# Two aggregations over edges: operands of two VectorE comparisons and products placed in PSUM, and four gather buffers for two

**Profiler page.** One profiled execution on the slowest core, in us unless ns is written; L12 is line 12 of the kernel. 1 busy time (PEld: TensorE's weight loads), 2 busy tenths in 40 slices (PEclk: granted clock), 3 DMA queues, 4 the chain that ended last, 5 costly groups with the idle time before them and its releaser, 6 DMA issues. The chain is left out here.

```text
span 7339.8 us, 127765 instructions
## 1 busy us (share of the span) xinstructions
PE 5118.8 (70%) x36456; PEld 4895.9 (67%) x36457; DVE 3968.6 (54%) x7168; ACT 1309.2 (18%) x2487; POOL 5347.0 (73%) x5308
## 2 busy tenths in 40 slices
PE   3666666666667777777777776666666666658888
PEld 3666666666667777777777765666666666657777
DVE  4555555555555777777777764212111222139998
ACT  1000000000001000000000002222222222239997
POOL 2777777777764777777777773777777777778886
PEclk8555555555555555555555555555555555569999
DMA  2111111111111111111111111111121111123333
GB/s 52 25 25 25 25 25 25 25 25 25 25 23 33 24 24 25 25 24 24 25 24 24 25 22 52 57 57 56 55 57 56 57 57 55 56 67 107 106 106 87
DMA packets 315375, 314.47 MB, mean 43 GB/s; under 512 B 177112, under 2 KB 177370, under 8 KB 315142
## 3 DMA queue, kind: packets, MB, share of 16 engines
q0 software_dynamic: 150528, 155.24, 9.6%
q1 hardware_dynamic: 163510, 158.44, 8.1%
q10 hardware_dynamic: 1298, 0.30, 0.0%
HBM read 246.95 MB, written 66.68 MB: 43 GB/s over the span
## 5 line engine op out<-in xcount | busy, mean ns | idle before, releaser
L609 PE MATMUL agg_sums<-agg_rows,agg_one_hot 128*128 128x65 f32 x12544 | 2772.5, 419 | 1221.2 <-DMA agg_rows<-h_table,agg_index 679.6
L609 PEld LDWEIGHTS agg_sums<-agg_rows,agg_one_hot 128*128 128x128 f32 x12544 | 2705.6, 332 | 1299.2 <-issue 1042.7
L584 POOL DMA_INDIRECT agg_rows<-g_table,agg_index x1568 | 1613.6, 1029 | 588.3 <-issue 483.8
L974 POOL DMA_INDIRECT sorted_edges<-place_rows,place_index x1568 | 1519.2, 969 | 609.0 <-issue 486.0
L584 POOL DMA_INDIRECT agg_rows<-h_table,agg_index x1568 | 1539.6, 982 | 564.5 <-issue 505.3
L1108 DVE COPY place_rows<-src_f 128x8 f32 (+1 forms) x196 | 34.8, 177 | 1535.1 <-DMA sorted_edges<-place_rows,place_index 1534.3
L590 ACT CAST agg_index<-src_f 128x8 uint32 (+1 forms) x392 | 77.1, 197 | 4075.7 <-DVEq L694 4069.9
L679 DVE TENSOR_TENSOR acc<-acc,agg_sums 128x130 f32 x392 | 114.0, 291 | 1164.2 <-PE agg_sums L609 1164.2
L1004 PE MATMUL place_attr_ps<-ident,place_attr 128*128 128x128 f32 x784 | 212.0, 425 | 717.0 <-DVE place_hot L1073 706.2
L1014 PE MATMUL place_rows_ps<-edge_attr_w,place_attr_t 128*128 128x64 f32 x3136 | 705.2, 419 | 0.4 <-PE place_rows_ps L992 0.4
L1014 PEld LDWEIGHTS place_rows_ps<-edge_attr_w,place_attr_t 128*128 128x128 f32 x3136 | 688.6, 331 | 0.5 <-issue 0.5
(11 more groups left out here) (168 smaller groups left out, 5904.8 us busy)
## 6 DMA issues: line engine op xcount, KB each, us to landing
by_src_edges<-sorted_edges SPq DMA_DIRECT2D x293, 260.0 KB, 2.6
place_attr<-in_edge_attr SPq DMA_DIRECT2D x195, 256.0 KB
agg_rows<-h_table,agg_index POOLq DMA_INDIRECT x1568, 2.4
agg_rows<-g_table,agg_index POOLq DMA_INDIRECT x1568, 2.5
sorted_edges<-place_rows,place_index POOLq DMA_INDIRECT x1568
place_b_win<-b_table SPq DMA_DIRECT2D x196, 48.0 KB
b_table<-edge_in_rows SPq DMA_DIRECT2D x14, 336.0 KB, 2.7
h_table<-conv_in_rows SPq DMA_DIRECT2D x14, 224.0 KB, 2.4
```

The lines of the kernel that those rows point to most:

```text
L584: pool.indirect_dma_start(rows[:, h, t, 0:D], None, table, bass.IndirectOffsetOnAxis(ap=index[h][:, t:t + 1], axis=0)).then_inc(landed[h], 16)
L609: mm = pe.matmul(to[:, 0:D1], hot[:, t, :], rows[:, h, t, :], start=(t == 0), stop=(t == CH - 1), skip_group_check=True)
L974: pool.indirect_dma_start(k.sorted, bass.IndirectOffsetOnAxis(ap=index[h][:, t:t + 1], axis=0), rows[h][:, t, :], None).then_inc(scattered ...
```

**Timings so far.**

| | before |
|---|---|
| time, median of 3 (lowest to highest) | 7313.27 us (7310.84 to 7369.94) |
| profiled execution: its time, its span | 7341.54 us, 7339.8 us |
| busy: TensorE, VectorE, ScalarE, GpSimd | 5118.8, 3968.6, 1309.2, 5347.0 us |
| mean granted TensorE clock | 0.562 of full speed |
| TensorE idle before the products of both aggregations (L609), of it until gathered rows of the first had landed | 1221.2, 679.6 us |
| VectorE idle before the adds of both aggregations (L679), all until TensorE's sums were there | 1164.2 us |

**Computes.**

```python
def _sage_conv(x, src, dst, Wl, Wr, b):
    agg = segment_sum(x[src], dst, num_segments=N)
    cnt = segment_sum(ones(E), dst, num_segments=N)
    mean = agg / maximum(cnt, 1.0)[:, None]
    return mean @ Wl.T + b + x @ Wr.T

h = maximum(layernorm(x), 0.0)
x = x + sage_conv(relu(sage_conv(h, src, dst, W1l, W1r, b1)), src, dst, W2l, W2r, b2)
h = maximum(layernorm(x), 0.0)
# edge network: relu([h[src], h[dst], edge_attr] @ W1 + b1) @ W2 + b2, mean by src
x = x + segment_mean(msg, src)
```

**Patch.** In `members` of both classes the iota of 98 windows is read from the copy that lies in PSUM (the one that the one-hot comparison reads) and no longer from SBUF. In `Ranking` the tile `places` lies in an unused quarter of the PSUM tile `before_ps`. The gathered rows, the indices and their three groups of semaphores have four buffers for two, and the loops of all engines hold four chunks in a turn for two; one-hot tiles and sums keep two buffers.

```diff
+AHEAD = 4
-        rows, one_hot = o.tmp("rows", [P, 2, CH, D1]), o.tmp("one_hot", [P, 2, 2, CH, W])
-        index, shifted = pair(o.tmp, "index", [P, CH], U32), o.tmp("shifted", [P, CH])
+        rows, one_hot = o.tmp("rows", [P, AHEAD, CH, D1]), o.tmp("one_hot", [P, 2, 2, CH, W])
+        index, shifted = several(AHEAD, o.tmp, "index", [P, CH], U32), o.tmp("shifted", [P, CH])
...
-        s = sorting(k, o)
         iota = o.psum("iota", [P, 512])
+        s = sorting(k, o, iota)
...
-        index_ready, landed, rows_used = (pair(o.sem, t) for t in ("index_ready", "landed", "rows_used"))
+        index_ready, landed, rows_used = (several(AHEAD, o.sem, t) for t in ("index_ready", "landed", "rows_used"))
...
-            with pool.Fori(0, NCH // 2) as i:
-                for h in range(2):
+            with pool.Fori(0, NCH // AHEAD) as i:
+                for h in range(AHEAD):
...
-            with act.Fori(1, NCH // 2) as i:
-                for h in range(2):
+            with act.Fori(1, NCH // AHEAD) as i:
+                for h in range(AHEAD):
                     act.wait_ge(rows_used[h], i)
-                    put_index(2 * i + h, h)
+                    put_index(AHEAD * i + h, h)
...
-            with pe.Fori(1, NCH // 2) as i:
-                for h in range(2):
-                    chunk(2 * i + h, h, i, False)
+            with pe.Fori(1, NCH // AHEAD) as i:
+                for q in range(AHEAD):
+                    chunk(AHEAD * i + q, q, i, False)
...
-            with dve.Fori(1, NCH // 2) as i:
-                both(2 * i, 0)
-                both(2 * i + 1, 1)
+            with dve.Fori(1, NCH // AHEAD) as i:
+                for q in range(AHEAD):
+                    both(AHEAD * i + q, q)
...
 # Counting.members
-        link(dve, dve.tensor_tensor(self.member[:], wide(self.k.iota[:, 0:WINDOWS], 2, shape),
+        link(dve, dve.tensor_tensor(self.member[:], wide(self.iota[:, 0:WINDOWS], 2, shape),
...
 # Ranking.__init__
-        self.places, self.chosen, self.first = o.tmp("places", [P, WINDOWS]), o.tmp("chosen", [P, CH, WINDOWS]), o.tmp("first", [P, CH])
+        self.chosen, self.first = o.tmp("chosen", [P, CH, WINDOWS]), o.tmp("first", [P, CH])
         self.before_ps = o.psum("before_ps", [P, 4, P])
+        self.places = self.before_ps[:, 2, 0:WINDOWS]
...
 # Ranking.members
-        dve.tensor_tensor(self.member[h][:], wide(self.k.iota[:, 0:WINDOWS], 1, shape),
+        dve.tensor_tensor(self.member[h][:], wide(self.iota[:, 0:WINDOWS], 1, shape),
...
 # Ranking.sort
-        link(dve, dve.tensor_tensor(self.places[:], self.before_ps[:, 0, 0:WINDOWS], k.next_place[:], ALU.add), self.step, 5 * c + 1)
-        link(dve, dve.tensor_tensor(self.chosen[:], self.member[h][:], wide(self.places[:], 1, [P, CH, WINDOWS]), ALU.mult), self.step, 5 * c + 2)
+        link(dve, dve.tensor_tensor(self.places, self.before_ps[:, 0, 0:WINDOWS], k.next_place[:], ALU.add), self.step, 5 * c + 1)
+        link(dve, dve.tensor_tensor(self.chosen[:], self.member[h][:], wide(self.places, 1, [P, CH, WINDOWS]), ALU.mult), self.step, 5 * c + 2)
```

More of the change, by code:

```diff
@@ L51 @@
 EPS = 1e-5
-assert GROUPS * GW == WINDOWS and HALF * 2 == NCH and NCH - FULL == 1 and REST_P * CH == E - FULL * CE
+assert GROUPS * GW == WINDOWS and HALF * 2 == NCH and NCH - FULL == 1 and NCH % AHEAD == 0 and REST_P * CH == E - FULL * CE
 assert 1 << W_SHIFT == W and 1 << UE_SHIFT == UE
@@ L604, in _, with add_up, chunk @@
             pe.reg_mov(windows, 0)
-            def add_up(to, hot, h):
+            def add_up(to, hot, q):
                 for t in range(CH):
-                    mm = pe.matmul(to[:, 0:D1], hot[:, t, :], rows[:, h, t, :], start=(t == 0), stop=(t == CH - 1), skip_group_check=True)
+                    mm = pe.matmul(to[:, 0:D1], hot[:, t, :], rows[:, q, t, :], start=(t == 0), stop=(t == CH - 1), skip_group_check=True)
                 return mm
-            def chunk(c, h, used, first):
+            def chunk(c, q, used, first):
+                h = q % 2
                 count = pe.value_load(k.win_row[0:1, bass.ds(NCH + c, 1)], min_val=1, max_val=WINDOWS)
                 s.prefix(pe, c, h)
-                wait_alone(pe, landed[h], 16 * CH * (used + 1))
+                wait_alone(pe, landed[q], 16 * CH * (used + 1))
                 pe.wait_ge(hot_ready, c + 1)
@@ L621, in chunk @@
                 for w in range(2):
-                    mm = add_up(sums[h][:, w, :], one_hot[:, h, w], h)
+                    mm = add_up(sums[h][:, w, :], one_hot[:, h, w], q)
                 mm.then_inc(product, 1)
@@ L628, in chunk @@
                         pe.wait_ge(more_ready, pe.snap(windows, min_val=1, max_val=NCH * WINDOWS))
-                        add_up(more_sums, more_hot, h).then_inc(more_product, 1)
-            for h in range(2):
-                chunk(h, h, 0, True)
-            with pe.Fori(1, NCH // 2) as i:
-                for h in range(2):
-                    chunk(2 * i + h, h, i, False)
+                        add_up(more_sums, more_hot, q).then_inc(more_product, 1)
+            for q in range(AHEAD):
+                chunk(q, q, 0, q < 2)
+            with pe.Fori(1, NCH // AHEAD) as i:
+                for q in range(AHEAD):
+                    chunk(AHEAD * i + q, q, i, False)
         @block.vector
@@ L670, in windows_of, with add @@
                 return count, dve.value_load(k.win_row[0:1, bass.ds(c, 1)], min_val=0, max_val=WINDOWS - 1)
-            def add(c, h, count, base):
+            def add(c, q, count, base):
+                h = q % 2
                 part = node_rows(base, 2)
@@ L693, in add, with both @@
                         dve.reg_add(first, first, 1)
-                dve.sem_inc(rows_used[h], 1)
-            def both(c, h):
+                dve.sem_inc(rows_used[q], 1)
+            def both(c, q):
+                h = q % 2
                 make(c, h)
@@ L700, in both @@
                 s.members(dve, c, h)
-                add(c - 1, 1 - h, count, base)
+                add(c - 1, (q - 1) % AHEAD, count, base)
                 s.sort(dve, c, h)
@@ L706, in _ @@
             s.sort(dve, 0, 0)
-            both(1, 1)
-            with dve.Fori(1, NCH // 2) as i:
-                both(2 * i, 0)
-                both(2 * i + 1, 1)
-            add(NCH - 1, 1, *windows_of(NCH - 1))
+            for q in range(1, AHEAD):
+                both(q, q)
+            with dve.Fori(1, NCH // AHEAD) as i:
+                for q in range(AHEAD):
+                    both(AHEAD * i + q, q)
+            add(NCH - 1, AHEAD - 1, *windows_of(NCH - 1))
             dve.wait_ge(added, NCH)
@@ L722, with __init__ @@
 class Counting:
-    def __init__(self, k, o):
+    def __init__(self, k, o, iota):
+        self.iota = iota
         self.k, self.member, self.edges = k, o.tmp("member", [P, WINDOWS, CH]), o.tmp("edges", [P, WINDOWS])
```

**Predicted.** GpSimd was taken to pace both aggregations. From 7313 us, 160 us for stretched gathers and 25 us for the four buffers came off, giving 7128 us, with 7065 to 7210 us to hold it 8 times in 10.

**After the run.** Faster: a run takes 2.6% less time than it did.

The changed kernel takes 7143.17 us (median of 4 runs, 7126.6 to 7149.54) where the kernel before takes 7325.74 us (median of 4, 7310.84 to 7369.94). The ratio is 0.9738, with a 95% interval of 0.9689 to 0.9786. The profiled executions took 7137.11 and 7341.54 us, with spans of 7135.3 and 7339.8 us.

A forecast was written before the change was run, and what follows sets the result against it.

The forecast's parts named there:

- GpSimd paces both aggregations: Both aggregations: each chunk is eight gathers back to back on GpSimd, with almost no gap but 0.30 us before each.
- the stretched gathers: Gathers of both aggregations: busy 124.0 and 50.0 us beyond 0.95 us each; nine tenths of 174.0 us, about 160 us, goes.
- The picture behind that term: Gathers ending while VectorE runs an operation with both inputs in SBUF are stretched, 0.95 to 1.43 us beside the product.
- the four buffers: GpSimd's issue idle time in both aggregations, 34.9 and 13.4 us too much: half, about 25 us, goes.
- the remark: GpSimd's idle time in the aggregations: the 2.25 us gaps are not explained by buffers.
- no other engine takes the gain away: Aggregations: VectorE still waits 1.8 us a chunk for TensorE's sums, while the chunk shortens by 0.6 us.
- The fear that a loop of twice the length brings more of the gaps: Aggregation loops: two more 2.25 us gaps per turn of four chunks, 382 us, giving 7510 us; slower by over 1%: 0.03.

**Why the prediction was right.**

The kernel was predicted at 7128 us and took 7143.17 us. The main cause: a gather that starts while VectorE runs an operation with two inputs in SBUF was held until that operation ended, and the PSUM operands end that. With the PSUM operands alone, and two buffers as before, the two aggregations took 4010.9 us from first to last gather for 4163.8 us, 152.9 us of the 210.3 us that the whole change saves there; the gathers' busy time fell from 1539.6 and 1613.6 us to 1498.7 and 1491.6 us. With the four buffers alone it was still 1535.9 and 1601.5 us. And when, in the changed kernel, the one-hot comparison was given a second input in SBUF, the aggregations became 199.2 us longer. The rest, 57.4 us, came with the four buffers, which took away waits of GpSimd between gathers.

Point by point:

- That GpSimd paces both aggregations was right. The aggregations became 210.3 us shorter, and GpSimd's busy time in the gathers and its idle time between them fell by 153.1 and 57.3 us, which is the same 210 us.
- For the stretched gathers 160 us were predicted, nine tenths of 174.0 us; 153.1 us were measured. No gather is stretched by these operations any more. What is left to 174.0 us is in the reckoning: the base of 0.95 us was a little short of an undisturbed gather (median 0.952 us before, 0.955 us after, over 3,136 gathers), and two long gathers at the start, of 7.1 and 1.7 us, stay.
- The picture behind that term had one detail wrong. It said that a gather is stretched when it *ends* under VectorE's operation. The gather that it showed for this starts under the product and ends 0.82 us after it. In the trace it is one that *starts* under the operation: it takes about 0.82 us more from that operation's end, and one that started before the operation takes its 0.95 us though it ends under it. It made no difference to the sum, but it is what explains why two such comparisons back to back cost no more than one (0.51 us a pair).
- For the four buffers 25 us were predicted, half of an excess of 48.3 us of issue time, with the remark that the gaps of 2.25 us (GpSimd idle before one gather in 112, with no wait that the profile shows) are not explained by buffers. This term was too small, and the remark was wrong. Issue time fell by 33.8 us, which is all of the excess, as the gap before each gather is 0.305 us and not 0.30; the 23.5 us of waits for an index, which were not in the excess, went too. With four buffers alone the aggregations took 73.3 us less, 57.5 us of it idle time. The long gaps vanished entirely, and came back when GpSimd was held to two chunks ahead with the four buffers in place (16 in each aggregation, 4013.3 us for 3953.5 us).
- That no other engine takes the gain away was right: VectorE waited 1.8 us a chunk for TensorE's sums before, and waits 1.27 us after.
- The fear that a loop of twice the length brings more of the gaps of about 2 us did not come true. With loops of four chunks and two buffers there were 13 in each aggregation, as with loops of two; with four buffers there were none.

The two errors go in opposite directions, 7 us less for the gathers and 32 us more for the idle time, and so the sum was 25 us short. Its 185 us compare with 210.3 us in the aggregations, 204.5 us between the spans of the profiled executions and 182.6 us between the medians. The stages around the aggregations differ by up to some 32 us each from run to run, so that 185 lies so close to 182.6 is luck.

**What to carry to other kernels.**

Where GpSimd issues the transfers that set the pace, look in the timeline at what VectorE runs when an issue takes longer than the shortest one; if it is an operation on two SBUF tensors, try one operand in PSUM, where it cost VectorE nothing here (0.96 us for the member comparison from either). Count such operations by how many issues can start under them: two back to back held about one here (with the one-hot comparison reading SBUF, 392 pairs cost 199.2 us). And let the issuing engine run ahead of its consumers by more chunks than the steady state needs: here the trace put only 23.5 us of idle time down to two buffers being too few, and the step to four still gave 57 us beside the PSUM operands (4010.9 to 3953.5 us).

**What the runs showed of the hardware that was not expected.**

The hold is exact: over the 389 gathers that the member comparisons of both aggregations and the product stretched past 1 us in the kernel before, duration less the rest of VectorE's operation lies between 0.82 and 0.84 us. An operation that starts 0.1 us after a gather does not touch it. In the run with four buffers alone one gather is held and one is not:

```profile
2900.26 0.96 DVE L842 TENSOR_TENSOR agg_member<-iota,src_window 128x784 bf16<-128x784 f32 x1
2900.78 1.27 POOL L585 DMA_INDIRECT agg_rows<-g_table,agg_index  x1 [0.30 <-issue]
...
2904.86 0.95 POOL L585 DMA_INDIRECT agg_rows<-g_table,agg_index  x1 [0.30 <-issue]
2904.97 0.98 DVE L853 TENSOR_TENSOR agg_chosen<-agg_member,agg_places 128x784 f32<-128x784 bf16 x1
```

The gather at 2904.86 had a start of 0.11 us over the product and takes 0.95 us. Nor does the gather hold VectorE for long. In the kernel before, 30 member comparisons of the first aggregation started within 0.01 us of a gather and took 1.00 to 1.02 us for 0.96, and the gather its 0.95. One of them:

```profile
217.40 0.95 POOL L584 DMA_INDIRECT agg_rows<-h_table,agg_index  x1 [0.30 <-issue]
217.40 1.00 DVE L751 TENSOR_TENSOR agg_member<-iota,src_window 128x784 f32<-128x784 f32 x1
```

It fits that a gather needs what VectorE holds only for a moment at its start, as it would to read its indices, which lie in SBUF; that this is what it reads there was not tried.

Operations with two SBUF inputs are not the only ones beside which a gather is long. At the start of the first aggregation, in all seven kernels, two gathers end 0.12 us after the end of a cast, which has one input. In the kernel before:

```profile
141.66 7.16 POOL L584 DMA_INDIRECT agg_rows<-h_table,agg_index  x1 [0.30 <-issue]
147.78 0.91 DVE L740 CAST agg_window_i<-src_f 128x1568 int32<-128x1568 f32 x1
149.12 1.72 POOL L584 DMA_INDIRECT agg_rows<-h_table,agg_index  x1 [0.30 <-issue]
149.74 0.98 DVE L742 CAST src_window<-agg_window_i 128x1568 f32<-128x1568 int32 x1
```

No run tried these operations by themselves.

TensorE's granted clock is what made stages outside the aggregations differ between runs. In the stage between the two aggregations, for the products that write `conv_in_rows_ps`, the windows give stretch and length, then busy time and count of PE, PEld, DVE and ACT, the clock, the DMA share and GB/s. First the changed kernel, then the one with four buffers and GpSimd held to two chunks ahead:

```profile
2130.00:2195.00 65.00, 42.66 (x179) 39.13 (x180) 7.46 (x12) 6.39 (x12) 0.50 0.18 43
2172.00:2207.00 35.00, 23.34 (x182) 21.04 (x182) 7.72 (x13) 6.58 (x13) 1.00 0.33 81
```

42.66/179 is 0.24 us a product at a granted clock of 0.50 (1.2 GHz), and 23.34/182 is 0.13 us at 1.00 (2.4 GHz). The stage took 89.2 us in the first and 61.7 us in the second. The stage ahead of the first gather took 133.8 to 136.2 us in five traces, where such products start 0.112 us apart, and 164.4 and 165.6 us in two (PSUM operands alone, four buffers alone), where they start 0.213 us apart. The products of the aggregations themselves start 0.213 us apart in all seven kernels, so no difference between the aggregations comes from the clock. (For the first aggregation with the PSUM operands alone the profile gives a clock of 1.00; its trace has no record of the clock before 2195 us, and the products kept the pace that they have at 0.50.)
